# The last step of each attention head, min(exp, 1) plus the residual, on GpSimd in two operations

## What was changed

GpSimd takes over `finish`. For every head it waits for the exponential, writes min(grown, 1) over `grown`, waits for the positive part in `xs`, and adds `grown` to `xs`. VectorE's operation, which did both in one, is gone; its wait for `l_x` ahead of `product` stays.

```diff
@@ pool
             pool.affine_select(out=tidy[:, :], in_=tidy[:, :], compare_op=ALU.not_equal, fill=1.0,
-                               base=0, pattern=[[-1, 4]], channel_multiplier=1)
+                               base=0, pattern=[[-1, 4]], channel_multiplier=1).then_inc(S("tidy"), 1)
+
+            pool.wait_ge(S("tidy"), 2)
+            for h in range(H):
+                pool.wait_ge(S("l_exp"), h + 1)
+                pool.tensor_scalar(grown[:, :, :], grown[:, :, :], 1.0, None, ALU.min).then_inc(S("l_min"), 1)
+                pool.wait_ge(S("l_min"), h + 1)
+                pool.wait_ge(S("l_pos"), h + 1)
+                pool.tensor_tensor(xs[:, :, :], xs[:, :, :], grown[:, :, :], ALU.add).then_inc(S("l_x"), 1)
@@ dve
-            def finish(h):
-                dve.wait_ge(S("l_exp"), h + 1)
-                dve.wait_ge(S("l_pos"), h + 1)
-                dve.scalar_tensor_tensor(xs[:, :, :], grown[:, :, :], 1.0, xs[:, :, :], ALU.min, ALU.add)\
-                   .then_inc(S("l_x"), 1)
-
@@ dve, the loop over heads
                         if j == 9:
                             positive(h - 1)
-                        if j == 13:
-                            finish(h - 1)
                     if j == 14:
                         if h:
                             dve.wait_ge(S("l_x"), h)
@@ dve, after the last head
             positive(H - 1)
-            finish(H - 1)
```

## The program it belongs to

```python
def _L3_gnn_ref(x, adj, W, a1, a2):
    Wh = jnp.einsum('nd,hdo->hno', x, W)
    f1 = jnp.einsum('hno,ho->hn', Wh, a1)
    f2 = jnp.einsum('hno,ho->hn', Wh, a2)
    e = jax.nn.leaky_relu(f1[:, :, None] + f2[:, None, :], negative_slope=0.2)
    e = jnp.where(adj[None, :, :] > 0, e, NEG_INF)
    attention = jax.nn.softmax(e, axis=-1)
    h_prime = jnp.einsum('hnm,hmo->hno', attention, Wh)
    out = jax.nn.elu(h_prime)
    return jnp.transpose(out, (1, 0, 2)).reshape(x.shape[0], HEADS * OUT_DIM)
...
    h = jnp.maximum(_layernorm(x, axis=-1), 0.0)
    x = x + _L3_gnn_ref(h, adj, L3_gnn_W, L3_gnn_a1, L3_gnn_a2)
```

## Where the time went without the edit

| | before |
|---|---|
| median of 3 runs | 1510.3 us (1505.73 to 1514.86) |
| profiled execution | 1507.2 us, span 1505.1 us |
| TensorE busy | 1389.1 us (92%) |
| VectorE busy | 1119.6 us (74%) |
| ScalarE busy | 735.9 us (49%) |
| GpSimd busy | 13.5 us (1%) |
| 1380 to 1410 us: VectorE, ScalarE, TensorE busy | 29.46, 30.00, 27.99 us |

### Profiler output for the unedited kernel

One profiled execution on the slowest core, in us unless ns is written; L12 is line 12 of the kernel. 1 busy time (PEld: TensorE's weight loads), 2 busy tenths in 40 slices (PEclk: granted clock), 3 DMA queues, 4 the chain that ended last, 5 costly groups with the idle time before them and its releaser, 6 DMA issues.

```text
span 1505.1 us, 31975 instructions
## 1 busy us (share of the span) xinstructions
PE 1389.1 (92%) x13478; PEld 925.8 (62%) x13478; DVE 1119.6 (74%) x1926; ACT 735.9 (49%) x666; POOL 13.5 (1%) x24
## 2 busy tenths in 40 slices
PE   3998767699999999999999999989999999999996
PEld 2544656544444444444344444437999999999996
DVE  4728767899633333589667777669999999999996
ACT  3744768722200000122101111187999999999970
POOL 0010000000000000000000000001000000000000
PEclk9999789999999999999999999989999999999998
DMA  2287999555430001122222223364140340340310
GB/s 91 88 253 232 301 312 276 140 139 153 106 112 28 28 28 28 36 51 54 56 62 76 79 84 112 97 220 145 57 98 21 79 98 17 82 97 3 59 40 20
DMA packets 207181, 152.68 MB, mean 101 GB/s; under 512 B 174684, under 2 KB 174882, under 8 KB 201932
## 3 DMA queue, kind: packets, MB, share of 16 engines
q1 hardware_dynamic: 206784, 148.99, 35.9%
q10 hardware_dynamic: 288, 2.10, 0.3%
HBM read 91.77 MB, written 34.05 MB: 84 GB/s over the span
## 4 chain that ended last, share of the span: by engine, by line
PE 82%; DVE 7%; DMA 6%; issue 2%; ACT 2%; POOL 0%; SPq 0%; DVEq 0%; ACTq 0%; POOLq 0%
PE PS L541 28%; PE PS L1375 27%; PE PS L473 19%; DMA arena<-arena 5%; PE PS L570 3%; DVE rows L1130 2%; PE PS L1324 1%; PE PS L1293 1%; ACT neigh_code L902 1%; DVE arena L1212 1%; PE PS L434 1%; PE PS L1339 1%; PE PS L1343 1%; ACT small L889 0%; DMA arena<-h_rows 0%
## 5 line engine op out<-in xcount | busy, mean ns | idle before, releaser
L1375 PE MATMUL PS<-arena,rows 128*128 128x130 f16 x7744 | 446.6, 221 | 14.1 <-DVE rows L1130 14.1
L1375 PEld LDWEIGHTS PS<-arena,rows 128*128 128x128 fp8e5 x7744 | 445.3, 98 | 15.5 <-DVE rows L1130 15.3
L933 ACT ACTIVATE rows<-arena,small 128x2708 int8<-128x2708 f32 x176 | 432.2, 2537 | 13.1 <-DMA arena<-f_rows 6.8
L541 PE MATMUL PS<-rows,arena 128*128 128x512 f16 x1936 | 422.8, 380 | 5.4 <-DVE rows L361 3.4
L541 PEld LDWEIGHTS PS<-rows,arena 128*128 128x128 bf16 x1936 | 188.3, 98 | 231.5 <-DVE rows L361 3.9
L473 PE MATMUL PS<-arena 128*128 128x512 f16 x1320 | 292.6, 383 | 9.9 <-DMA arena<-arena 9.9
L473 PEld LDWEIGHTS PS<-arena 128*128 128x128 f16 x1320 | 129.3, 99 | 163.6 <-issue 15.3
L388 ACT ACTIVATE small<-small 128x1 f32<-128x1 f32 x88 | 17.5, 199 | 366.1 <-DVE small L310 366.1
L486 DVE TENSOR_SCALAR arena<-neigh_code 128x2816 bf16 (+1 forms) x44 | 71.2, 1618 | 129.6 <-PE PS L541 129.6
L1130 DVE SCALAR_TENSOR_TENSOR rows<-rows,small,neigh_code 128x677 int32<-128x677 int32 x176 | 154.5, 920 | 4.0 <-PE PS L1375 3.0
L1133 DVE SCALAR_TENSOR_TENSOR rows<-rows,neigh_code 128x677 int32<-128x677 int32 x176 | 139.8, 861 | 1.2 <-PE PS L1375 1.1
(11 more groups left out here) (164 smaller groups left out, 1105.0 us busy)
## 6 DMA issues: line engine op xcount, KB each, us to landing
rows<-in_adj SPq DMA_DIRECT2D x21, 1354.0 KB, 7.5
arena<-f_rows SPq DMA_DIRECT2D x8, 1408.0 KB, 10.4
self_rows<-arena SPq DMA_DIRECT2D x22, 256.0 KB, 3.1
arena<-self_rows SPq DMA_DIRECT2D x22, 256.0 KB, 2.6
x_rows<-rows SPq DMA_DIRECT2D x22, 256.0 KB, 2.0
h_rows<-arena SPq DMA_DIRECT2D x22, 256.0 KB, 2.0
arena<-h_rows SPq DMA_DIRECT2D x22, 256.0 KB, 2.7
arena<-x_rows SPq DMA_DIRECT2D x8, 704.0 KB, 7.9
```

The costliest lines, as they stand in the source:

```text
L541: ins = pe.matmul(PS[:, 6 + s, :], blk[:, s, j, :], Y[:, j, part, :], start=j == 0 and part == 0, stop=j == NT - 1 and part == 1)
L933: act.activation(signs[:, s % SRING, 0:N], frow[h % 2][:, 0:N], ACT.Sign, bias=nf2[:, h, j:j + 1], scale=-1.0).then_inc(S("l_sign"), 1)
L1375: ins = pe.matmul(PS[:, b, c:c + 2 * OC], near8[:, unit(h, part, j) % RING, i * P:(i + 1) * P], piece[:, j].rearrange("p s c -> p (s c)"), ...
```

## Timing with the edit

Slower: a run takes 1.5% more time than it did.

The changed kernel took 1532.65 us (median of 4 runs, 1526.67 to 1534.35), the kernel before on the same chip 1508.68 us: a ratio of 1.0146, 95% interval 1.0103 to 1.019, so 22 us slower. The ratio is worked out from the single runs: their means, 1531.58 and 1509.49 us, are 22.1 us apart, the medians 24.0 us. Forecast were 1532 us, with a range of 1514 to 1541 us. The profiled execution took 1533.19 us, its span 1531.2 us, 26.1 us above the span before.

The account below looks back on a forecast made before the run. Engines were taken as nearly level, so VectorE's loss per head reaches the end almost whole. 1510.3 + 20 for seven heads + 2.5 at the end = 1533 us; predicted 1532 us, range 1514 to 1541 us.

Parts of the forecast that it names:

- What VectorE loses per head reaches the end almost whole: Attention heads of some 58 us: engines nearly level, TensorE idle only 14.1 us, so VectorE's loss lengthens the kernel almost fully.
- One reading beside it: Whole kernel: TensorE was said to idle only 14.1 us, all of it for VectorE's masks.
- The turns: In each head GpSimd and VectorE's two-input masks alternate: GpSimd's 4.3 us replace 1.62, about 2.9 us per head; held likelier.
- The size of GpSimd's work: GpSimd's two operations per head: minimum an estimated 1.4 us, addition 1.4 to 2.9 us; 4.3 us charged.
- Seven heads: The seven last steps inside the loop, at about 2.9 us each, cost about 20 us.
- The end: After the last exponential: minimum and addition finish at 1502.4 us, where the old addition ended at 1499.96; 2.5 us more.
- The alternative: In each head GpSimd works beside VectorE's masks; the next product starts near 1103.4 us, 0.3 us later per head.
- The strongest way to not slower: GpSimd overlaps, its addition takes as long as its minimum, VectorE's saving stands: 1508 us; chance within 0.5% 0.13, faster 0.03.
- its cap: In the heads, VectorE's saving of 1.62 us is limited because ScalarE is busy nearly without a break too.

## Looking back

### Why the prediction was right

**The main cause.** The change is 22 us slower (ratio 1.0146). GpSimd's two operations, 3.8 and 2.7 us alone, lie between ScalarE's exponential and VectorE's next product, which overwrites the exponentials; and while they read memory, VectorE's two-input operations are held off. A head, from one exponential to the next, takes 61.19 instead of 58.04 us over the five heads in the middle, and there are seven of them (the first grew by 3.99 us); the end of the kernel takes 4.6 us more. Each of the two mechanisms is enough by itself. Taken apart, with the length of a head:

| | product waits for GpSimd | product doesn't wait (exponentials in memory of their own) |
|---|---|---|
| GpSimd reads (minimum, addition) | 61.19 us (the change) | 61.01 us |
| GpSimd only writes (five writes of zeros, as long) | 61.29 us | 57.63 us |

Only with both taken away is the loss in the heads gone. Some 0.85 of the 61.29 us go with a lower TensorE clock in that kernel (last section). At the clock of the changed kernel the wait alone would make an estimated 6.67 + 53.77 = 60.44 us, 2.4 us more than before; the other 0.75 us of the change is that GpSimd's pair, held off by masks in its turn, and the chain around it take 7.42 instead of 6.67 us. Why wait and contention don't add up is seen in VectorE's time: in the change it loses 2.84 us in a blocked mask and 2.57 us idle at the product; without the wait that idle time is gone, but the product itself is blocked and takes 4.12 instead of 1.64 us.

**"What VectorE loses per head reaches the end almost whole": right.** With the exponentials in memory of their own, so that the product waits no longer, VectorE was busy 3.63 us more per head than before, and the head grew by 2.97. The missing 0.66 us was idle time, which fell from 0.93 to 0.27 us per head. The prediction had nothing of the kind in its sum. The two stretches of five heads, before and in that kernel (us, length, busy time of TensorE, its weight loads, VectorE, ScalarE and GpSimd, granted clock, DMA share, GB/s):

```profile
1155.48:1445.68 290.20, 280.16 (x4831) 279.30 (x4828) 285.56 (x391) 288.71 (x127) 0.00 (x0) 0.98 0.25 59
...
1151.80:1456.86 305.06, 285.75 (x4844) 284.15 (x4842) 303.69 (x387) 289.25 (x127) 36.10 (x10) 0.97 0.24 56
```

They also show that ScalarE had only 0.3 us of idle time per head before, less than VectorE's 0.93. That idle time of VectorE is also why GpSimd's addition alone, with the minimum left out, cost next to nothing: heads of 58.28 us and a ratio of 0.997. One reading beside it was wrong: 14.1 us is what TensorE waited for masks in the attention, not its idle time over the kernel, where it was busy 1389.1 of 1505.1 us. Nothing in the sum hangs on it.

**The turns: right, and shown.** The prediction held it likelier that GpSimd and VectorE's two-input operations take turns. The kernel before, with GpSimd's pair on unused memory beside it and nothing waiting for it, took 1546.41 us against 1513.87 us. With writes only, of the same length, it took 1513.33 us. In the changed kernel the mask behind the minimum took 3.76 instead of 0.92 us. The Trainium skill, "SBUF — State Buffer", section "Who interferes with whom", says that a VectorE instruction with two SBUF inputs contends with a GpSimd instruction that reads SBUF and not with one that only writes; both halves are borne out here, the second by masks of 919 ns beside the writes against 921 before.

**The size of GpSimd's work: too small.** The prediction had 1.4 us for the minimum and 1.4 to 2.9 us for the addition, 4.3 us at most. Alone, at the end of the kernel, they took 3.78 and 2.68 us, 6.46 in sum: the addition lies in its range, the minimum took 2.7 times its estimate. The estimate took the time per element from an operation of another kind (a selection, 2.70 us for 2816 bf16 elements). The Trainium skill, "GPSIMD Engine Reference", section "4.1 Engine selection", calls one-input work on GpSimd roughly line-rate and two-input work about twice as slow as VectorE; here VectorE took 1.62 us for both steps in one operation, the one-input minimum is 2.3 times that and the addition 1.65 times, so the measurement goes against the page in the order of the two.

**Why the total came out right all the same: in part luck.** The prediction charged the whole estimate of 4.3 us and some hand-over time to VectorE in exchange for 1.62, about 2.9 us per head; the measured growth is 3.15 us. The work was 6.46 us, but VectorE felt less of it: in the changed kernel it lost 2.84 us in the blocked mask and 2.57 us at the product, 5.4 in sum, the saved 1.62 us goes off, and its other idle time gave 0.64 us. So two errors, work put too small and VectorE's share of it too large, nearly cancel. Seven heads were put at 20 us. In the two traces the start of the first exponential is 1.5 us earlier and that of the last 21.4 us later (1518.01 against 1496.59), so the seven heads grew by 22.9 us. The end was put at 2.5 us and is 4.6 us, by the minimum's size. Sum of the traces: 21.4 + 4.6 = 26.0 of the 26.1 us between the spans; the runs as a whole are only 22 to 24 us apart, as the profiled execution before was one of the faster ones. The forecast growth of 22.5 us is close to that of the runs, but below the 26 us of the two traces in which its terms can be checked one by one; that the time was met within 1 us is luck.

**The alternative was priced wrong.** Had GpSimd worked beside the masks, the prediction said, the product would start 0.3 us later per head; seven times that and its 2.5 us at the end would be 1515 us, within 0.5% of the kernel before. With the real durations that isn't so: with writes of the same length, which block nothing, the heads took 61.29 us and the kernel 1539.14 us against 1509.86 us. With the minimum left out, and the turns still there, the time was 1509.72 us against 1513.87 us. So with operations as long as these it makes no difference to a head whether the engines overlap, and with the addition alone neither wait nor turns cost anything to speak of: the length of GpSimd's work decided. Whether turns alone would have cost 20 us with work as short as was estimated, no run shows.

**The strongest way to not slower: its cap was right.** The prediction said that VectorE's saving is capped by ScalarE. With neither wait nor turns a head took 57.63 us with ScalarE busy throughout, 0.4 us less than before, for all of VectorE's 1.62 us; seven of them don't pay for the 4.7 us at the end, and the kernel took 1514.12 us against 1509.86 us.

### What to carry to other kernels

Before work is moved to an idle engine, find the place where the busy engine next needs its result (or its memory) and compare the idle engine's whole chain with the time from its input to that place, 3.47 or 4.25 us in the heads here against 7.42 us needed; and take the duration from a row of the same operation, as a similar one can be off by more than a factor of two (1.4 us estimated, 3.78 us measured). Then ask whether the two engines can work side by side at all: GpSimd operations that read SBUF stopped VectorE's two-input operations for most of the time (2.84 of the 3.70 us that were left of a minimum, 2.48 of the 2.62 us left of an addition), so the move took more of VectorE's time than it gave. To take away only the wait, or only the contention, brings next to nothing where each alone fills the same gap (61.29 and 61.01 us against 61.19 us).

### What the runs showed of the hardware

- On GpSimd a minimum of 128x1408 f32 against a constant took 3.78 us, an addition of two such operands 2.68 us, and a write of zeros of that size 1.27 us, each with VectorE out of the way or unaffected.
- The hold did not last for the whole instruction on the side of VectorE: a mask that started 0.17 us after a minimum of 3.87 us lost 2.84 us, so it got on some 0.9 us before the minimum's end in the profile, whose spans on GpSimd are rough.
- GpSimd work that reads, on which nothing waits, isn't free beside a busy VectorE: a minimum and an addition of this size cost 5.1 us per head.
- A lower TensorE clock goes with the 0.8 us by which a head was longer than expected in the kernel where GpSimd only writes and the product waits for it. Shown first is the granted clock shortly after TensorE's wait at the change from a head's first part to its second, in the kernel before (two heads), then in that kernel (columns: stretch, its length, busy time of TensorE, its weight loads, VectorE, ScalarE and GpSimd, granted clock, DMA share, GB/s):

```profile
1112.00:1115.00 3.00, 2.81 (x50) 2.82 (x51) 3.00 (x5) 3.00 (x3) 0.00 (x0) 1.00 1.29 246
...
1170.00:1173.00 3.00, 3.00 (x31) 3.00 (x29) 3.00 (x6) 3.00 (x3) 0.00 (x0) 0.50 1.35 235
```

```profile
1180.00:1183.00 3.00, 3.00 (x32) 3.00 (x30) 3.00 (x5) 3.00 (x2) 0.00 (x0) 0.52 1.31 244
```

In the kernel before the clock was at its upper level, 2.4 GHz, in one head and at the lower, 1.2 GHz, at the same place of the next, both times after a wait of 2.01 us; what decides which of them it is stays open. Where it was low, VectorE's eight collections of the banks behind it took 4.43 instead of 3.58 us:

```profile
1115.14 3.58 DVE L1155 TENSOR_REDUCE arena<-PS 128x195 f32<-128x390 f32 x8
...
1172.35 4.43 DVE L1155 TENSOR_REDUCE arena<-PS 128x195 f32<-128x390 f32 x8
```

In the kernel with writes that are waited for they took 4.42 or 4.43 us in each of the first six heads. TensorE had waited 2.65 us there, as it had in the changed kernel, where the clock stayed at its upper level. A head there is made up of 6.67 us from the exponential's end to the product and 54.60 us from there to the end of the next exponential, 61.27 in sum. In the changed kernel the collections took 3.58 us in the head read and the second part 53.77 us, and 7.42 + 53.77 = 61.19. Before, the second part was 53.75 and 54.60 us by turns and the first 4.25 and 3.47 us, which makes heads of 58.0 us either way: ScalarE, idle for only 0.3 us per head, set the pace, and the slack ahead of the product swallowed the slower clock. The change used that slack up.
